# Interleaving gated and 4-bit feed-forward steps, with a whole fp32 down projection, in the last stage of a two-layer transformer kernel on eight cores

**Profile.** The page is one execution under the profiler, slowest core; times in us unless marked ns, Lnnn a source line. Parts: engine busy times, 40 slices in busy tenths (PEclk is TensorE's granted clock), DMA queues, the critical chain, the costliest instruction groups (busy, mean ns, idle before and its releaser), DMA issues. The chain is left out here.

```text
span 362.6 us, 4901 instructions; the slowest of 8 cores (357.6 to 362.6 us)
## 1 busy us (share of the span) xinstructions
PE 312.4 (86%) x1846; PEld 220.5 (61%) x1846; DVE 253.8 (70%) x327; ACT 194.1 (54%) x345; POOL 149.1 (41%) x130
## 2 busy tenths in 40 slices
PE   0696978689999999799998857998799977999996
PEld 0464757455645655455354526887677766888885
DVE  5897536789786876962456987799769999932113
ACT  1459372155577775677957623554279912363321
POOL 5334210012432503624122772669344756675430
PEclk9999999999999999989999985999899998999999
DMA  6700000140001001001300202225122120002001
GB/s 185 228 0 1 2 0 2 49 98 2 2 2 38 23 0 61 0 1 61 105 14 1 60 0 68 51 58 116 47 71 54 49 72 0 2 0 58 2 1 58
DMA packets 9967, 14.87 MB, mean 41 GB/s; under 512 B 2356, under 2 KB 5176, under 8 KB 9944
## 3 DMA queue, kind: packets, MB, share of 16 engines
q1 hardware_dynamic: 9944, 14.57, 15.1%
HBM read 13.97 MB, written 0.52 MB: 40 GB/s over the span
## 5 line engine op out<-in xcount | busy, mean ns | idle before, releaser
L676 DVE TENSOR_REDUCE kept_mx<-t_ps 128x2 f32<-128x1024 f32 x64 | 62.6, 1019 | 19.4 <-PE t_ps L661 18.3
L1056 ACT ACTIVATE t_pr<-t_ps 128x512 f32<-128x512 f32 (+3 forms) x128 | 49.5, 439 | 42.3 <-PE t_ps L1128 40.6
L1128 PE MATMUL t_ps<-kept_qs,kept_ks 128*128 128x512 f32 (+3 forms) x192 | 61.1, 386 | 5.0 <-ACT t_pr L1056 2.1
L1021 POOL TENSOR_SCALAR_AFFINE_SELECT t_pr<-t_pr 128x512 f32<-128x512 f32 x32 | 21.5, 672 | 95.7 <-ACT t_pr L1056 95.7
L661 PE MATMUL t_ps<-kept_ks,kept_qs 128*128 128x512 f32 (+3 forms) x160 | 46.3, 371 | 5.6 <-DVE kept_mx L676 5.6
L1128 PEld LDWEIGHTS t_ps<-kept_qs,kept_ks 128*128 128x128 f32 x192 | 34.0, 189 | 27.1 <-ACT t_pr L1056 15.8
L1323 POOL TENSOR_TENSOR b_fl<-b_gg,b_fh 128x512 fp32r<-128x512 f32 x23 | 34.2, 1488 | 31.8 <-ACT b_fh L1376 31.8
L1053 ACT ACTIVATE t_pr<-t_ps,kept_prefix 128x512 f32<-128x512 f32 x64 | 39.3, 689 | 13.1 <-PE t_ps L1128 12.7
L1112 PE MATMUL t_ps<-t_pr,kept_vv 128*32 128x512 f32 (+3 forms) x384 | 41.3, 502 | 1.8 <-POOL t_pr L1021 1.5
L1555 DVE TENSOR_TENSOR b_gg<-b_ps,b_gg 128x512 f32<-128x512 f32 x24 | 16.3, 678 | 36.6 <-ACT b_gg L1369 36.6
L661 PEld LDWEIGHTS t_ps<-kept_ks,kept_qs 128*128 128x128 f32 x160 | 26.9, 190 | 23.7 <-DVE kept_mx L676 18.9
(11 more groups left out here) (231 smaller groups left out, 736.1 us busy)
## 6 DMA issues: line engine op xcount, KB each, us to landing
early_stage<-in_w_swiglu SPq DMA_DIRECT2D x4, 512.0 KB, 4.0
early_stage<-in_gu_codes SPq DMA_DIRECT2D x8, 256.0 KB, 2.6
early_stage<-in_gu_scales SPq DMA_DIRECT2D x64, 32.0 KB, 2.0
a_xb<-in_x SPq DMA_DIRECT2D x2, 512.0 KB, 8.7
early_stage<-in_dn_codes SPq DMA_DIRECT2D x4, 256.0 KB, 2.6
early_stage<-in_dn_scales SPq DMA_DIRECT2D x32, 32.0 KB, 2.1
b_raw_out<-in_w_out SPq DMA_DIRECT2D x2, 512.0 KB, 3.9
a_raw<-in_w SPq DMA_DIRECT2D x1, 960.0 KB, 9.0
```

The costliest lines, as they stand in the source:

```text
L676: return nc.vector.tensor_reduce(dst, scores, AX_X, ALU.max)
L1021: nc.gpsimd.affine_select(out=d, in_=d, compare_op=ALU.is_ge, fill=0.0, base=0, pattern=[[0, G], [1, P]], channel_multiplier=-1)\
L1056: nc.scalar.activation(pr[:, k % P_SLOTS, i, off:CW], ps[:, score_bank(G * k + i), off:CW], ACT.Exp, scale=float(D) ** -0.5).then_inc(exp_ ...
L1128: nc.tensor.matmul(ps[:, score_bank(u), off:CW], ks[:, i % 2, g, kt * P:kt * P + P], qs[:, 2 * g + i // 2, c * CW + off:c * CW + CW], star ...
```

**Timings so far.**

| what | value |
|---|---|
| median of 3 runs | 364.47 us (364.4 to 365.02) |
| profiled execution, its own time | 364.36 us |
| span in the profile, slowest core | 362.6 us |
| PE busy over the span | 312.4 us (86%) |
| DVE busy | 253.8 us (70%) |
| ACT busy | 194.1 us (54%) |
| POOL busy | 149.1 us (41%) |
| 230 to 242 us: PE, DVE, ACT, POOL busy | 12.00, 11.90, 6.63, 7.63 us of 12 |
| 278 to 290 us: the same | 11.39, 11.90, 11.93, 8.62 us of 12 |
| 290 to 302 us: the same | 8.49, 11.93, 2.70, 6.10 us of 12 |
| 326 to 338 us: the same | 12.00, 2.08, 4.25, 7.65 us of 12 |

**Task.**

```python
x = x + attention(xn) + binarized_linear(xn)      # layer 0, x is 4 x 1024 x 256, xn = layernorm(x)
xn = layernorm(x)
# layer 1, gated mean; DFF = 1024
q, k, v = split(rms(xn) @ w_qkv.T)
w = exp(rms(k))
y = sigmoid(rms(q)) * cumsum(w * v) / (cumsum(w) + 1e-6)
u, g = split(y @ w_swiglu.T)
a = xn + (u * silu(g)) @ w_out.T
# layer 1, 4-bit; MLP_DIM = 2048, weights are 4-bit codes times a scale for each 32
f = (gelu(xn @ Wg.T) * (xn @ Wu.T)) @ Wd.T
out = x + a + f
```

**Change tried.** The order of the steps becomes 4-bit 0 to 11, gated 0 and 1, then gated 2 to 5 and 4-bit 12 to 15 by turns, then gated 6 and 7. The work that makes `y` stands between the first twelve steps; two of nine dequantizations of this phase stand behind it. For 4-bit steps the down projection takes the unsplit product in `gg` and an unsplit slice in `down`, in one fp32 product in place of three; the high and low parts of both are no longer made. Gate and up slices go round a ring of four split slots, down slices round one of two whole slots. `fh` and `fl` have two slots in place of three.

```diff
-RING = 5
+RING, DOWN_RING = 4, 2
 def hi_of_slice(nc, act, early, i):
     act.wait_ge(early["dq"], (i + 1) * DQ)
-    nc.scalar.activation(early["ring"][i % RING][0], early["bits"][i % 2].bitcast(F32), ACT.Copy).then_inc(early["slice_hi"], 1)
+    if is_down(i):
+        whole = early["down"][:, i // 3 % DOWN_RING]
+        nc.scalar.activation(whole, early["bits"][i % 2].bitcast(F32), ACT.Copy).then_inc(early["slice_whole"], 1)
+    else:
+        nc.scalar.activation(early["ring"][split_slot(i)][0], early["bits"][i % 2].bitcast(F32), ACT.Copy).then_inc(early["slice_hi"], 1)
 def lo_of_slice(nc, pool, early, i):
+    if is_down(i):
+        return
...
-FRING = 3
+FRING, SPLIT_RING = 3, 2
-DEQUANT_AT = {0: 3, 1: 4, 2: 5, 4: 6, 5: 7, 6: 8, 7: 9, 9: 10, 11: 11}
+DEQUANT_AT = {0: 3, 1: 4, 2: 5, 4: 6, 5: 7, 8: 8, 11: 9, 12: 10, 14: 11}
-RECIPROCAL_AT = {EXP_AT + 3: (0,), EXP_AT + 4: (1,), EXP_AT + 5: (2,), EXP_AT + 6: (3,)}
-Y_AT = EXP_AT + 7
-CUM_K_AT, CUM_V_AT, QUOT_AT, MUL_AT = EXP_AT + 1, EXP_AT + 2, EXP_AT + 3, EXP_AT + 6
-OUT_HI_AT = {15: 0, 17: 1}
+CUM_K_AT, CUM_V_AT, QUOT_AT, MUL_AT = EXP_AT + 1, EXP_AT + 2, EXP_AT + 3, EXP_AT + 4
+RECIPROCAL_AT = {QUOT_AT: (0, 1), MUL_AT: (2, 3)}
+Y_AT = EXP_AT + 5
+OUT_HI_AT = {Y_AT: 0, Y_AT + 3: 1}
+BEFORE_Y, BETWEEN = 12, 2
+ORDER = list(range(BEFORE_Y)) + list(range(MF, MF + BETWEEN))
+for i in range(MF - BEFORE_Y):
+    ORDER += [MF + BETWEEN + i, BEFORE_Y + i]
+ORDER += range(MF + BETWEEN + MF - BEFORE_Y, STEPS)
...
             for u in range(STEPS):                      # ACT
-                if u:
+                if u and ORDER[u - 1] >= MF:
                     f_hi(u - 1)
...
-                if u < STEPS - 1:                       # POOL
+                if ORDER[u] >= MF and u < STEPS - 1:
                     f_lo(u)
...
             def sum_out(u):                             # PE
-                if u < STEPS - 1:
-                    pe.wait_ge(fl_done, u + 1)
+                if ORDER[u] < MF:
+                    pe.wait_ge(f_done, u + 1)
+                elif u < STEPS - 1:
+                    pe.wait_ge(fl_done, split_before(u) + 1)
...
+                step = ORDER[u]
+                if step < MF:
...
+                    whole = early["down"][:, step // QUARTER % DOWN_RING, step % 2, (step // 2 % 2) * E:(step // 2 % 2) * E + E]
+                    for t in range(TC):
+                        r = slice(t * P, t * P + P)
+                        mm = nc.tensor.matmul(ps[:, BANK_OUT + t // 2, (t % 2) * E:(t % 2) * E + E], gg[:, u % FRING, r], whole,
+                                              start=u == 0 and t % 2 == 0, stop=False, skip_group_check=True)
+                    mm.then_inc(summed, 1)
+                    return
```

More of the change, by code:

```diff
@@ L774, in early_buffers @@
     parts = stage[:, :].rearrange("p (s n) -> p s n", n=CW)
-    halves = [qs[:, i, :] for i in range(4)] + [ks[:, 0, i, :] for i in range(2)]
+    halves = [qs[:, i, :] for i in range(8)]
     columns = [ks[:, 1, i, :].rearrange("p (k s) -> p k s", k=KE) for i in range(2)]
-    halves += [qs[:, 4 + i, :] for i in range(4)]
     ring = [tuple(h.rearrange("p (e n) -> p e n", e=NIBBLES) for h in halves[2 * i:2 * i + 2]) for i in range(RING)]
@@ L792, in early_buffers @@
             "codes_in": [sem(f"codes_in{i}") for i in range(2)],
-            "dq": sem("dq"), "slice_hi": sem("slice_hi"), "slice_lo": sem("slice_lo"),
+            "dq": sem("dq"), "slice_hi": sem("slice_hi"), "slice_lo": sem("slice_lo"), "slice_whole": sem("slice_whole"),
             "ln": sem("ln"), "ln_pool": sem("ln_pool"), "rows_scaled": sem("rows_scaled"),
@@ L817, in dequantize @@
     if i >= 2:
-        dve.wait_ge(early["slice_lo"], i - 1)
+        wait_slice(dve, early, i - 2)
     for e in range(NIBBLES):
@@ L829, in dequantize, with is_down, split_slot, wait_slice @@
                                    ALU.mult, ALU.mult).then_inc(dq, 1)
+def is_down(i):
+    return i % 3 == 2
+def split_slot(i):
+    return (2 * (i // 3) + i % 3) % RING
+def wait_slice(engine, early, i):
+    if is_down(i):
+        engine.wait_ge(early["slice_whole"], i // 3 + 1)
+    else:
+        engine.wait_ge(early["slice_lo"], i - i // 3 + 1)
 def hi_of_slice(nc, act, early, i):
     act.wait_ge(early["dq"], (i + 1) * DQ)
-    nc.scalar.activation(early["ring"][i % RING][0], early["bits"][i % 2].bitcast(F32), ACT.Copy).then_inc(early["slice_hi"], 1)
+    if is_down(i):
+        whole = early["down"][:, i // 3 % DOWN_RING]
+        nc.scalar.activation(whole, early["bits"][i % 2].bitcast(F32), ACT.Copy).then_inc(early["slice_whole"], 1)
+    else:
+        nc.scalar.activation(early["ring"][split_slot(i)][0], early["bits"][i % 2].bitcast(F32), ACT.Copy).then_inc(early["slice_hi"], 1)
 def lo_of_slice(nc, pool, early, i):
-    hi, lo = early["ring"][i % RING]
-    pool.wait_ge(early["slice_hi"], i + 1)
+    if is_down(i):
+        return
+    hi, lo = early["ring"][split_slot(i)]
+    pool.wait_ge(early["slice_hi"], i - i // 3 + 1)
     nc.gpsimd.tensor_tensor(lo, early["bits"][i % 2].bitcast(F32), f32(hi), ALU.subtract).then_inc(early["slice_lo"], 1)
@@ L1233, with split_before, place @@
 LN_EXP_AT, EXP_AT = MEANS_AT, MEANS_AT + 1
-RECIPROCAL_AT = {EXP_AT + 3: (0,), EXP_AT + 4: (1,), EXP_AT + 5: (2,), EXP_AT + 6: (3,)}
-Y_AT = EXP_AT + 7
-CUM_K_AT, CUM_V_AT, QUOT_AT, MUL_AT = EXP_AT + 1, EXP_AT + 2, EXP_AT + 3, EXP_AT + 6
-OUT_HI_AT = {15: 0, 17: 1}
+CUM_K_AT, CUM_V_AT, QUOT_AT, MUL_AT = EXP_AT + 1, EXP_AT + 2, EXP_AT + 3, EXP_AT + 4
[7 more added lines that the diff above has]
+ORDER += range(MF + BETWEEN + MF - BEFORE_Y, STEPS)
+def split_before(u):
+    return sum(step >= MF for step in ORDER[:u])
+def place(step):
+    return ORDER.index(step)
 def phase_b(nc, w_out, packed, out, kept, early):
@@ L1262, in phase_b @@
         yh, yl = xh, xl
-        fh, fl = sb("fh", [P, FRING, CW], F32R), sb("fl", [P, FRING, CW], F32R)
+        fh, fl = (kept["ks"][:, 0, i, :].rearrange("p (s n) -> p s n", s=SPLIT_RING) for i in range(2))
+        early["down"] = sb("down", [P, DOWN_RING, NIBBLES, CW])
         gg = sb("gg", [P, FRING, CW])
@@ L1303, in load_out @@
                   .then_inc(wout_in[i], 16)
-            for i in range(EARLY_LOADS, SLICES):
+            for i in range(EARLY_LOADS, SLICES - 2):
                 load_slice(sp, early, packed, i)
-            for i in range(2):
-                load_out(i)
+            load_out(0)
+            for i in range(SLICES - 2, SLICES):
+                load_slice(sp, early, packed, i)
+            load_out(1)
             for i in range(2):
@@ L1321, in f_lo @@
             def f_lo(u):
-                pool.wait_ge(fh_done, u + 1)
-                nc.gpsimd.tensor_tensor(fl[:, u % FRING, :], gg[:, u % FRING, :], f32(fh[:, u % FRING, :]), ALU.subtract)\
+                pool.wait_ge(fh_done, split_before(u) + 1)
+                slot = split_before(u) % SPLIT_RING
+                nc.gpsimd.tensor_tensor(fl[:, slot, :], gg[:, u % FRING, :], f32(fh[:, slot, :]), ALU.subtract)\
                   .then_inc(fl_done, 1)
@@ L1359, in slot_free @@
             def slot_free(i):
-                if i >= RING:
-                    q, kind = divmod(i - RING, 3)
-                    act.wait_ge((ug_ready, ug_ready, summed)[kind], QUARTER * (q + 1))
+                if i >= 3 * 2:
+                    act.wait_ge(summed if is_down(i) else ug_ready, place(QUARTER * (i // 3 - 1) - 1) + 1)
             def gate(u):
@@ L1367, in gate @@
                 if u >= FRING:
-                    act.wait_ge(fl_done, u - FRING + 1)
+                    if ORDER[u - FRING] < MF:
+                        act.wait_ge(summed, u - FRING + 1)
+                    else:
+                        act.wait_ge(fl_done, split_before(u - FRING) + 1)
                 nc.scalar.activation(gg[:, u % FRING, :], ps[:, BANK_UG + 2 * (u % 2), :],
-                                     ACT.Gelu_apprx_tanh if u < MF else ACT.Silu).then_inc(act_done, 1)
+                                     ACT.Gelu_apprx_tanh if ORDER[u] < MF else ACT.Silu).then_inc(act_done, 1)
             def f_hi(u):
                 act.wait_ge(f_done, u + 1)
-                if u >= FRING:
-                    act.wait_ge(summed, u - FRING + 1)
-                nc.scalar.activation(fh[:, u % FRING, :], gg[:, u % FRING, :], ACT.Copy).then_inc(fh_done, 1)
+                k = split_before(u)
+                if k >= SPLIT_RING:
+                    act.wait_ge(summed, place(MF + k - SPLIT_RING) + 1)
+                nc.scalar.activation(fh[:, k % SPLIT_RING, :], gg[:, u % FRING, :], ACT.Copy).then_inc(fh_done, 1)
             def out_hi(i):
@@ L1482, in up_gate @@
                     pe.wait_ge(f_done, u - 1)
-                if u < MF:
-                    q, c = u // QUARTER, (u % QUARTER) * P
+                step = ORDER[u]
+                if step < MF:
+                    q, c = step // QUARTER, (step % QUARTER) * P
                     for i in range(2):
```

(32 more changed lines are left out.)

**Predicted.** The prediction took VectorE to bound the last stage until the gated steps' input, then TensorE: input at 307.5, 55 us behind it, 4 of residual and store make 366.5 us profiled, 368.0 us as time, range 363.0 to 372.5.

**After the run.** Slower: a run takes 2.5% more time than it did.

| what | before | after |
|---|---|---|
| median time | 364.65 us (364.4 to 365.02, 4 runs) | 373.98 us (373.43 to 374.28, 4 runs) |
| ratio after to before | | 1.0253, 95% interval 1.0235 to 1.0271 |
| profiled execution, span of its slowest core | 362.6 us (core 0) | 372.6 us (core 1) |

A forecast was written before the change was run, and what follows sets the result against it.

The forecast's parts named there:

- The kernel is bound by VectorE until the input is ready, then by TensorE: Last stage: VectorE sets the order of work until 322.4 us, when the gated steps' input is there; then TensorE alone.
- Behind the input stand twelve pairs of up and gate products and fourteen down projections (sums), 55 us in place of 36: TensorE's work after the gated steps' input: twelve pairs, six whole and eight split sums, 55 us, 19 more than before.
- TensorE stands idle ahead of the input: Between step 11 and the first gated step nothing is placed, so TensorE waits; no size was given.
- The input comes 11 to 19 us earlier, likeliest 15: Input `yl` of the gated steps at 307.5 us, from dequantizations and multiplications moved behind it and fewer VectorE collisions with GpSimd.
- two dequantizations were counted as gone: Ahead of the gated steps' input, VectorE loses two dequantizations, 2.8 us each without GpSimd beside them, more with it.
- 366.5 us in the profile, 368.0 us as the time: Whole kernel: 366.5 us profiled against 362.6 before, +4 us; 368.0 us by the clock of the runs.
- The rival, that relief of GpSimd would make it faster: VectorE's collisions with GpSimd worth more than counted: input at 302 us, time 362.5 us; faster was given 0.24.

**Why the prediction was right in direction and wrong in size.**

The cause of the measured 9.3 us: the new order leaves TensorE without work for 13.6 us ahead of the input of the gated steps, and the four 4-bit steps that could have stood there come behind it, where TensorE alone sets the end. With the new order alone the kernel took 381.5 us against 364.3, with the whole products and the split ring alone 359.8; with two of the four steps put back into the wait the changed kernel took 366.9 us in place of 374.0 (the other two were not tried). The whole fp32 products are not the cause; the part of the change that they belong to is a gain of 1.3% by itself (interval 0.8 to 1.8%).

Two steps of the prediction failed: it put the wait of TensorE at no cost behind it, where the lower clock cost 2.2 to 2.4 us, and it counted the input of the gated steps as 15 us earlier, where it came 11.2 to 14.1 us earlier by core, 12.5 on average. Point by point:

- *The kernel is bound by VectorE until the input is ready, then by TensorE.* Right behind the input, where the trace has one wait of TensorE of 0.5 us. Ahead of it only in part: in the changed kernel VectorE waits 7.2 us for the roots of the means, and the chain of waits runs over TensorE from 234.7 to 267.6 us.
- *Behind the input stand twelve pairs of up and gate products and fourteen down projections (sums), 55 us in place of 36.* Right: with the clock kept up by products without a use, 55.1 us stood from the first gated product to the residual addition, 35.9 before. Step by step the prices held: 2.76 us a pair, 1.73 us a whole sum against 1.4 us of a split one.
- *TensorE stands idle ahead of the input.* Right, it was named, 13.6 us of it, but its consequence was left out, and this is the first step that failed: the first gated pair behind it ran at the lower clock, 0.43 us a product in place of 0.23, 5.2 us in place of 2.8, and 57.3 us stood behind the input in place of 55. With the wait filled by products without a use the kernel took 371.7 us, 2.3 less.
- *The input comes 11 to 19 us earlier, likeliest 15.* The second step that failed, in its size: the first gated product came at 91.2 us behind the end of the stage before on every core, where it had stood at 102.4 to 105.3. On the core that the forecast was read from it came 13.9 us earlier. Behind the roots the work up to the input got 10.0 us shorter on every core (40.1 to 30.1 us between the multiplication with the roots and the last `y` product; 36.7 with the new order alone, 35.6 with the whole products alone). Ahead of the roots only 0.9 to 3.8 us were won, though work had left VectorE there too. Two things bear on this. First, two dequantizations were counted as gone, but only one left the stretch that VectorE limits: an eighth, kept ahead of the input, was moved into it out of the stretch where VectorE waits for the roots. It lasts about 2.7 us there. With the whole products alone, and with two steps put back into the wait of TensorE, it stood in the wait for the roots, and the multiplication with them began no later, at the same 56.2 us. No run changed this alone. Second, freed of its splits, GpSimd began the residual addition beside the first dequantization in place of the second, ahead of the first multiplication; that pair of shifts took 3.2 us in place of 0.75. With the addition held back the first multiplication came 2.4 us earlier and the input 0.4 to 1.8 us by core, and the time of 372.1 us does not tell a gain from none.
- *366.5 us in the profile, 368.0 us as the time.* The profiled execution had 372.6 us, 6.1 more: 1.1 us from the input (13.9 in place of 15), 2.3 behind it, mostly the clock, and 2.4 because another core was the slowest, whose stage began that much later (219.9 in place of 217.5 us). In the kernel before, the core that began its last stage last (219.8 us) had the shortest one, 138.2 us to the residual against 141.0 on the slowest core, which hid its late start; in the changed kernel all eight have 148.5 to 148.8 us. Why the cores differed before is open. About 0.3 us is left.
- *The rival, that relief of GpSimd would make it faster.* Its mechanism exists: with the whole products alone, where nearly all of this relief is had and the old order stays, the first gated product comes at 96.8 us, 5.6 to 8.5 us earlier by core, and 36.9 us behind it stand against 35.9. The new order spent more than it.

A whole product in four passes is what the Trainium skill names for true FP32 ("FP8 and Floating Point Precision", section "TensorE Precision Notes"). By an estimate from that count, four passes of 256 columns at 2.4 GHz are 0.427 us; the trace agrees, as a sum of four such products took 1.73 us.

What stays open: how the gain of the whole products shares out between fewer collisions and a shorter ScalarE, which no run took apart; and what the table loads between gated and 4-bit steps cost by themselves. Those of the step activations rose from 4 to 12 loads of 1.28 us, but behind the input TensorE waited for none that the trace shows.

**What to carry to other kernels.**

Work moved behind a join is free only as far as it was in the way ahead of it. Before moving it, count for each engine what it has left to do until the join. Here TensorE had time to spare ahead of the join, so the steps moved away only made a hole of 13.6 us; and VectorE gained only where it was the limit, 10.0 us behind the roots and 0.9 to 3.8 ahead of them. When an engine is freed of work, look at what it starts earlier, and beside whom. And compare all cores: the slowest one after the change need not be the slowest one before.

**What the runs showed of the hardware.**

- After a wait of 3.4 us TensorE came back at the lower clock in one trace, after 13.6 and 14.0 us in others; about 6 to 11 products of 512 columns then stood 0.43 us apart. In the kernel before it did so after 2.1 us (from 256.4 us on, core 0): eight transposes, and then the first four products of 512 columns 0.42 to 0.58 us apart. With 56 products in the gap and 0.9 us of wait left, the clock stayed.
- VectorE beside GpSimd: a pair of shifts in place took 0.75 us alone and 2.1 to 4.1 us beside a GpSimd subtraction or addition; two running sums 2.45 us alone and 4.57 us with one slice split beside them. Multiplications that read PSUM stayed at 0.6 to 0.7 us. The Trainium skill ("SBUF — State Buffer", section "Who interferes with whom") tells of a port pair shared by the two engines, which the one that issues first can hold for its whole instruction; the traces agree: 3.21 us for the pair and 4.57 us for the sums are 2.5 and 2.1 us more than alone, near the 2.8 and 2.3 us for which the GpSimd instruction ran beside each.

Timeline of DVE with whole products alone, core 3. A slice split had begun on POOL 0.7 us before the first pair; the next one began only at 296.92 us, behind the start of the second pair, and it was the split that took longer, 3.32 us in place of 2.4:

```profile
287.87 4.57 DVE L1600 TENSOR_TENSOR_SCAN b_wc<-b_one,b_carry,b_kk 128x512 f32<-128x512 f32 x2
...
295.61 2.46 DVE L1600 TENSOR_TENSOR_SCAN b_kc<-b_one,b_carry,b_vo 128x512 f32<-128x512 f32 x2
```
